# Staging the expert weights as bf16 in DRAM ahead of the expert stage, with less pipelining in four stages

**Profiler page.** The page is one execution under the profiler, slowest core; times in us unless marked ns, Lnnn a source line. Parts: engine busy times, 40 slices in busy tenths (PEclk is TensorE's granted clock), DMA queues, the critical chain, the costliest instruction groups (busy, mean ns, idle before and its releaser), DMA issues. The chain is left out here.

```text
span 12344.7 us, 114843 instructions; the slowest of 8 cores (12209.7 to 12344.7 us)
## 1 busy us (share of the span) xinstructions
PE 7606.8 (62%) x32944; PEld 3117.6 (25%) x32944; DVE 3884.8 (31%) x8513; ACT 2430.3 (20%) x5092; POOL 927.5 (8%) x1229
## 2 busy tenths in 40 slices
PE   3357668988988897655554553555555555555555
PEld 0122223333333342222221221222222222222221
DVE  3333334545545554312222330222222112222221
ACT  2112211211212121111111100222222212222221
POOL 1100000000000001111111001000000010000000
PEclk6567788988988998777776776666666666666665
DMA  3300022022112203332223222000000110000002
GB/s 104 68 23 27 17 53 41 21 39 39 33 29 41 41 22 60 48 77 75 75 75 89 43 44 50 1 1 1 1 1 1 25 17 1 1 1 1 1 1 28
DMA packets 262627, 404.68 MB, mean 33 GB/s; under 512 B 35320, under 2 KB 133944, under 8 KB 262016
## 3 DMA queue, kind: packets, MB, share of 16 engines
q0 software_dynamic: 108752, 203.87, 10.0%
q1 hardware_dynamic: 153264, 193.47, 5.2%
HBM read 349.38 MB, written 134.22 MB: 39 GB/s over the span
## 5 line engine op out<-in xcount | busy, mean ns | idle before, releaser
L290 PE MATMUL f_psU<-f_xs,f_wbuf 128*128 128x512 bf16 x8192 | 1912.5, 398 | 264.3 <-DMA f_wbuf<-f_w3t 140.2
L290 PE MATMUL f_psU<-f_hb,f_wbuf 128*128 128x512 bf16 x4096 | 1012.2, 405 | 308.1 <-ACT f_x2t L285 172.4
L290 PEld LDWEIGHTS f_psU<-f_xs,f_wbuf 128*128 128x128 bf16 x8192 | 823.0, 101 | 1354.6 <-issue 618.2
L294 PE MATMUL a_psT_bf<-a_identb_sb,a_qkp 128*128 128x128 bf16 (+1 forms) x1536 | 408.5, 266 | 934.0 <-ACT a_qp_fm L285 589.4
L285 ACT ACTIVATE f_x2t<-f_psU,f_b_sb 128x512 f32<-128x512 f32 x512 | 352.0, 688 | 2234.8 <-PE f_psU L290 786.3
L263 DVE CAST f_x<-f_psU 128x512 bf16<-128x512 f32 x512 | 354.2, 692 | 1279.9 <-PE f_psU L290 1279.9
L290 PEld LDWEIGHTS f_psU<-f_hb,f_wbuf 128*128 128x128 bf16 x4096 | 402.6, 102 | 934.1 <-issue 607.3
L285 ACT ACTIVATE a_qp_fm<-a_psT_bf 128x128 bf16<-128x128 bf16 (+1 forms) x1536 | 421.5, 274 | 867.4 <-PE a_psT_bf L294 867.4
L274 DVE TENSOR_REDUCE a_kmax<-a_psD 128x1 f32<-128x266 f32 x512 | 222.4, 434 | 994.9 <-PE a_psD L290 953.1
L274 DVE TENSOR_REDUCE a_col_a<-a_psD 128x1 f32<-128x266 f32 x512 | 222.5, 434 | 987.2 <-PE a_psT_bf L294 982.6
L290 PE MATMUL s_psA<-s_xn0b,s_sw 128*128 128x512 bf16 x1024 | 257.6, 397 | 445.8 <-DMA s_xn0b<-XN0B 357.1
(11 more groups left out here) (251 smaller groups left out, 9432.4 us busy)
## 6 DMA issues: line engine op xcount, KB each, us to landing
f_xn0b<-XN0B SPq DMA_DIRECT2D x512, 128.0 KB, 2.3
ln_xin<-x0f SPq DMA_DIRECT2D x64, 256.0 KB, 2.7
XN<-ln_xnf POOLq DMA_DIRECT2D x64, 256.0 KB, 5.2
ACC<-m_mo POOLq DMA_DIRECT2D x64, 256.0 KB, 2.3
f_wbuf<-f_w1t POOLq DMA_DIRECT2D x64, 256.0 KB, 4.1
f_wbuf<-f_w3t POOLq DMA_DIRECT2D x64, 256.0 KB, 4.1
f_wbuf<-f_w2t POOLq DMA_DIRECT2D x64, 256.0 KB, 4.1
ACC<-f_mo POOLq DMA_DIRECT2D x64, 256.0 KB, 4.2
```

The lines of the kernel that those rows point to most:

```text
L290: return self.emit(lambda: self.raw.matmul(out, lhsT, rhs, start=start, stop=stop), [lhsT, rhs], [out])
L294: return self.emit(lambda: self.raw.transpose(out, in_, ident), [in_, ident], [out])
```

**Starting point.**

- time, median of 2 runs: 12400.11 us (12385.76 to 12414.47)
- the profiled execution's own time: 12346.75 us
- its span, slowest core (core 5): 12344.7 us
- spans of the other cores: 12209.7 to 12336.4 us
- granted TensorE clock, mean of core 5: 0.732 of full speed
- PE busy: 7606.8 us (62%)
- DVE busy: 3884.8 us (31%)
- ACT busy: 2430.3 us (20%)
- GpSimd busy: 927.5 us (8%)
- stages on core 5, about: layernorm 0 to 490 us, mamba to 1610, moe to 5200, shared to 7000, rwkv and performer behind

**Task.**

```python
xn = _layernorm(x)                                     # x: (16, 2048, 1024)
x  = x + L0_attn(xn) + L0_ffn(xn)
xn = _layernorm(x)
x  = x + L1_attn(xn) + L1_ffn(xn)                      # performer, rwkv: not touched

def L0_attn(x):                                        # stage "mamba"
    xn = x * rsqrt(mean(x * x) + eps) * norm_w
    x_b, z = xn @ W1.T, xn @ W2.T
    xc = silu(causal_conv3(x_b, conv_w) + conv_b)
    delta = softplus(xc @ dw.T + db)
    B_bar = delta * (xc @ Bw.T + Bb)
    A_cum = clip(cumsum(delta * -softplus(A)), -20, 20)
    A_shift = concat(0, A_cum[:-1])
    h = exp(A_cum) * cumsum(B_bar * exp(-A_shift))     # 64 channels, along the tokens
    return ((h @ Cw.T + Cb + xc @ Dw.T + Db) * silu(z)) @ Wlast.T + x

def L0_ffn(x):                                         # 8 experts, top 2
    weights, idx = top_k(softmax(x @ gate_w.T), 2)
    xs = x[:, None, :] * weights[:, :, None]
    for e in range(8):                                 # stage "moe"; w1, w3, w2: 1024x1024 each
        h  = silu(xs @ w1[e].T + b1[e])
        y += sum(((h @ w2[e].T + b2[e]) * (xs @ w3[e].T + b3[e])) * (idx == e))
    return y + (silu(x @ sw1.T) * (x @ sw2.T)) @ sw3.T # stage "shared"
```

**Modification.** Six things change, all at once:

- The 24 expert matrices are converted from f32 to bf16 once, by 192 DMAs from DRAM to DRAM on the GpSimd queue: 48 behind the first layernorm's last stores, 144 behind mamba's last stores, each group ahead of that stage's barrier.
- `load_cls` in moe loads a matrix from there with one DMA of 2 MB on the SyncE queue, in the place of eight converting DMAs on the GpSimd queue.
- Mamba has no `front` and `back` any more: each chunk is emitted whole. The second buffers (`xcb2`, `zsf2`, `hb2`) and the two PSUM tiles `psY` are gone; the products of the old `back` go to `ps`. `zsf` becomes f32, and the squares get eight buffers for two.
- The first layernorm has two input buffers for four.
- The shared stage has two sets of input buffers (`tin`) for three; ACT's copy of the PSUM result (`zk`) is gone, and DVE adds from PSUM; the first add moves from GpSimd to DVE.
- The squares of the second layernorm get a buffer each, and are all emitted ahead of the sums.

```diff
-    xin_w = [st.enter_context(nc.sbuf_tensor(f"ln_xin{r}", [128, NJ * CHUNK], F32)) for r in range(4)]
+    xin_w = [st.enter_context(nc.sbuf_tensor(f"ln_xin{r}", [128, NJ * CHUNK], F32)) for r in range(2)]
     xnf_w = [st.enter_context(nc.sbuf_tensor(f"ln_xnf{r}", [128, NJ * CHUNK], F32)) for r in range(2)]
-    xin = [[xin_w[r][:, j * CHUNK:(j + 1) * CHUNK] for j in range(NJ)] for r in range(4)]
+    xin = [[xin_w[r][:, j * CHUNK:(j + 1) * CHUNK] for j in range(NJ)] for r in range(2)]
...
-    xcb2 = [[st.enter_context(nc.sbuf_tensor(f"m_xcb_{r}_{j}", [128, C], BF16)) for j in range(NJ)] for r in range(2)]
-    zsf2 = [[st.enter_context(nc.sbuf_tensor(f"m_zsf_{r}_{j}", [128, C], BF16)) for j in range(NJ)] for r in range(2)]
+    xcb = [st.enter_context(nc.sbuf_tensor(f"m_xcb_{j}", [128, C], BF16)) for j in range(NJ)]
+    zsf = [st.enter_context(nc.sbuf_tensor(f"m_zsf_{j}", [128, C], F32)) for j in range(NJ)]
...
-    psY = [st.enter_context(nc.psum_tensor(f"m_psY{i}", [128, C], F32)) for i in range(2)]
...
-    def front(gc):
...
-    def back(gc):
-        s, ch = divmod(gc, T // C)
-        sl = gc % 2
-        c0 = s * T + ch * C
-        for k in range(NJ):
-            Te.mm(psY[k % 2][:, :], cw_sb[:, k * 128:(k + 1) * 128], hb2[sl][:, :], start=True, stop=False)
-            for j in range(NJ):
-                Te.mm(psY[k % 2][:, :], dm(j, k), xcb2[sl][j][:], start=False, stop=(j == NJ - 1))
-            V.ts(yf[:, :], psY[k % 2][:, :], Cb_sb[:, k:k + 1], None, ALU.add)
-            V.tt(gb[k][:, :], yf[:, :], zsf2[sl][k][:, :], ALU.mult)
-        for k in range(NJ):
-            for j in range(NJ):
-                Te.mm(psY[k % 2][:, :], wl(j, k), gb[j][:, :], start=(j == 0), stop=(j == NJ - 1))
-            A_.act(mo[k % 2][:, :], psY[k % 2][:, :], AF.Copy)
-            G.dma(MAM[k * 128:(k + 1) * 128, c0:c0 + C], mo[k % 2][:, :], disjoint=True)
-
-    for gc in range(NG):
-        front(gc)
-        if gc > 0:
-            back(gc - 1)
-    back(NG - 1)
...
+    for s in range(SEQ_PER_CORE):
...
+        for ch in range(T // C):
...
+            A_.act(hb[:, :], h_t[:, :], AF.Copy)
+            for k in range(NJ):
+                Te.mm(ps[2 + k % 2][:, :], cw_sb[:, k * 128:(k + 1) * 128], hb[:, :], start=True, stop=False)
+                for j in range(NJ):
+                    Te.mm(ps[2 + k % 2][:, :], dm(j, k), xcb[j][:], start=False, stop=(j == NJ - 1))
+                V.ts(yf[:, :], ps[2 + k % 2][:, :], Cb_sb[:, k:k + 1], None, ALU.add)
+                V.tt(gb[k][:, :], yf[:, :], zsf[k][:, :], ALU.mult)
+            for k in range(NJ):
+                for j in range(NJ):
+                    Te.mm(ps[k % 2][:, :], wl(j, k), gb[j][:, :], start=(j == 0), stop=(j == NJ - 1))
+                mslot = k % 2
+                A_.act(mo[mslot][:, :], ps[k % 2][:, :], AF.Copy)
+                G.dma(MAM[k * 128:(k + 1) * 128, c0:c0 + C], mo[mslot][:, :], disjoint=True)
...
-        for j in range(NJ):
-            G.dma(wb[:, j * D:(j + 1) * D], src3d[e, j * 128:(j + 1) * 128, :])
+        L.dma(wb[:, :], WBF[cls][e, :, :])
...
-    tin_w = [st.enter_context(nc.sbuf_tensor(f"c_tin{r}", [128, nterm * C], F32)) for r in range(3)]
-    tin = [[tin_w[r][:, i * C:(i + 1) * C] for i in range(nterm)] for r in range(3)]
-    zk = [st.enter_context(nc.sbuf_tensor(f"c_zk{r}", [128, C], F32)) for r in range(2)]
+    tin_w = [st.enter_context(nc.sbuf_tensor(f"c_tin{r}", [128, nterm * C], F32)) for r in range(2)]
+    tin = [[tin_w[r][:, i * C:(i + 1) * C] for i in range(nterm)] for r in range(2)]
...
+        for k in range(2):
+            for i, t in enumerate(terms):
+                L.dma(tin[k][i], t[k * 128:(k + 1) * 128, c0:c0 + C])
         for k in range(NJ):
-            r = k % 3
+            r = k % 2
             for i in range(NI):
                 Te.mm(psA[k % 2][:, :], s3(i, k), g_w[:, i * C:(i + 1) * C], start=(i == 0), stop=(i == NI - 1))
-            A_.act(zk[k % 2][:, :], psA[k % 2][:, :], AF.Copy)
             xk = x1_w[:, k * C:(k + 1) * C]
-            Q.tt(xk, tin[r][0], tin[r][1], ALU.add)
+            V.tt(xk, tin[r][0], tin[r][1], ALU.add)
             for i in range(2, nterm):
                 V.tt(xk, xk, tin[r][i], ALU.add)
-            V.tt(xk, xk, zk[k % 2][:, :], ALU.add)
-            if k + 3 < NJ:
+            V.tt(xk, xk, psA[k % 2][:, :], ALU.add)
+            if k + 2 < NJ:
                 for i, t in enumerate(terms):
-                    L.dma(tin[(k + 3) % 3][i], t[(k + 3) * 128:(k + 4) * 128, c0:c0 + C])
+                    L.dma(tin[(k + 2) % 2][i], t[(k + 2) * 128:(k + 3) * 128, c0:c0 + C])
...
+            Q.tt(xsq[:, k * C:(k + 1) * C], xb16[:, k * C:(k + 1) * C], xb16[:, k * C:(k + 1) * C], ALU.mult)
         for k in range(NJ):
-            Q.tt(xsq2[k % 2][:, :], xb16[:, k * C:(k + 1) * C], xb16[:, k * C:(k + 1) * C], ALU.mult)
             Te.mm(ps_sum[0:1, :], ones_bf[:, 0:1], xb16[:, k * C:(k + 1) * C], start=(k == 0), stop=(k == NJ - 1))
-            Te.mm(ps_sq[0:1, :], ones_bf[:, 0:1], xsq2[k % 2][:, :], start=(k == 0), stop=(k == NJ - 1))
+        for k in range(NJ):
+            Te.mm(ps_sq[0:1, :], ones_bf[:, 0:1], xsq[:, k * C:(k + 1) * C], start=(k == 0), stop=(k == NJ - 1))
...
+    WBF = {c: nc.dram_tensor(f"WBF_{c}", [E, 128, NJ * D], BF16, kind="Internal").ap()
+           for c in ("w1", "w3", "w2")}
...
+            conv_jobs = []
+            for e in range(E):
+                for c, src in (("w1", hin["f_w1t"]), ("w3", hin["f_w3t"]), ("w2", hin["f_w2t"])):
+                    conv_jobs.append((c, e, src))
+
+            def emit_conv(P, G, jobs):
+                for c, e, src in jobs:
+                    for j in range(NJ):
+                        G.dma(WBF[c][e, :, j * D:(j + 1) * D], src[e, j * 128:(j + 1) * 128, :], disjoint=True)
+
             with ExitStack() as st:
                 emit_ln(P, engs, st, x0f, XN0, dst_b=XN0B, gw=hin["f_gwt"], sm_all=sm_all)
+                emit_conv(P, engs["G"], conv_jobs[:6])
             P.stage_barrier()
             with ExitStack() as st:
                 emit_mamba(P, engs, st, hin, XN0B, ACC0, dbg={} if debug else None)
+                emit_conv(P, engs["G"], conv_jobs[6:])
             P.stage_barrier()
             with ExitStack() as st:
-                emit_moe(P, engs, st, hin, sm_all, XN0B, ACC0, dbg={} if debug else None)
+                emit_moe(P, engs, st, hin, sm_all, XN0B, ACC0, WBF, dbg={} if debug else None)
```

More of the change, by code:

```diff
@@ L392, in emit_ln @@
         sl = ch % 2
-        s4 = ch % 4
         c0 = ch * CHUNK
         for j in range(NJ):
-            L.dma(xin[s4][j], src_hbm[j * 128:(j + 1) * 128, c0:c0 + CHUNK])
+            L.dma(xin[sl][j], src_hbm[j * 128:(j + 1) * 128, c0:c0 + CHUNK])
         for j in range(NJ):
-            A_.act(xb16[j][:], xin[s4][j], AF.Copy)
+            A_.act(xb16[j][:], xin[sl][j], AF.Copy)
             A_.act(xsq[j][:], xb16[j][:], AF.Square)
@@ L413, in emit_ln @@
         for j in range(NJ):
-            V.tt(xnf[sl][j], xin[s4][j], ps_r[:, :], ALU.mult)
+            V.tt(xnf[sl][j], xin[sl][j], ps_r[:, :], ALU.mult)
             V.tt(xnf[sl][j], xnf[sl][j], ps_mr[:, :], ALU.subtract)
@@ L494, in emit_mamba @@
     h_t = st.enter_context(nc.sbuf_tensor("m_h_t", [H, C], F32))
-    hb2 = [st.enter_context(nc.sbuf_tensor(f"m_hb{r}", [H, C], BF16)) for r in range(2)]
+    hb = st.enter_context(nc.sbuf_tensor("m_hb", [H, C], BF16))
     carryA = st.enter_context(nc.sbuf_tensor("m_carryA", [H, 1], F32))
@@ L498, in emit_mamba @@
     rms_row = st.enter_context(nc.sbuf_tensor("m_rms_row", [1, C], F32))
-    xsqb = [st.enter_context(nc.sbuf_tensor(f"m_xsqb_{j}", [128, C], BF16)) for j in range(2)]
+    xsqb = [st.enter_context(nc.sbuf_tensor(f"m_xsqb_{j}", [128, C], BF16)) for j in range(NJ)]
     psS = st.enter_context(nc.psum_tensor("m_psS", [1, C], F32))
@@ L515, in emit_mamba @@
     V.tt(Cb_sb[:, :], Cb_sb[:, :], Db_sb[:, :], ALU.add)
-    NG = SEQ_PER_CORE * (T // C)
-    def front(gc):
-        s, ch = divmod(gc, T // C)
-        sl = gc % 2
-        c0 = s * T + ch * C
[L523 to L526, removed]
-            for j in range(NJ):
-                V.memset(xbf[j][:, 0:2], 0.0)
-        for j in range(NJ):
-            L.dma(xn0b[sl][j], XN0[j * 128:(j + 1) * 128, c0:c0 + C])
-        for j in range(NJ):
[L532 to L537, removed]
-        for j in range(NJ):
-            V.stt(xn2b[j][:], xn0b[sl][j], normw[:, j:j + 1], psB[:, :], ALU.mult, ALU.mult)
-        if dbg is not None and gc == 0:
+    for s in range(SEQ_PER_CORE):
+        V.memset(carryA[:, :], 0.0)
+        V.memset(carryH[:, :], 0.0)
+        V.memset(acum_ext[:, 0:1], 0.0)
+        for j in range(NJ):
+            V.memset(xbf[j][:, 0:2], 0.0)
+        for ch in range(T // C):
+            gc = s * (T // C) + ch
+            sl = gc % 2
+            c0 = s * T + ch * C
+            for j in range(NJ):
+                L.dma(xn0b[sl][j], XN0[j * 128:(j + 1) * 128, c0:c0 + C])
```

(93 more changed lines are left out.)

**Outcome.** Run time went up by 1.9%.

| | before | changed |
|---|---|---|
| median of the timed runs | 12363.25 us (12248.08 to 12533.11, 10 runs) | 12569.19 us (12531.57 to 12800.23, 12 runs) |
| ratio, changed to before | 1 | 1.0194 (95%: 1.0151 to 1.0237) |
| profiled execution | 12346.75 us | 12543.22 us |

The changed kernel is slower by 1.9%. The medians of all runs stand 206 us apart and the fastest runs 283 us; in some executions one half of the chip has a lower clock and takes longer, and the ratio and the times compared in the experiments leave those out (so counted, the changed kernel's median is 12558.57 us).

What follows compares the result with a forecast made beforehand. The prediction took the stages to stand between barriers, so each adds its own change to the end: 290 - 200 + 35 + 70 = +195 us on 12400 us. It forecast 12600 us, range 12430 to 12850 us.

Steps and rivals of the forecast that it cites:

- Conversions: Behind first layernorm and mamba: 192 conversions exposed ahead of the barriers, 1.46 us each, +290 us after some overlap.
- Moe: Expert stage: 330 us of weight waits go, but late token loads expose about 15 us per expert change; net -200 us.
- The rival that PE would be held anyway: Expert change, token loads moved first: w2 load or DVE's order holds PE anyway; stage gains under 60 us.
- Mamba: Mamba: `back` groups now come behind PE's scan-chain wait, about +5 us for each of 8 chunks, +35 us, square buffers included.
- Shared stage: Shared stage: three serial `tin` loads, 9 us per k, set the pace; +9 us for each chunk, +70 us.
- The first layernorm's buffers: First layernorm: two input buffers still hold its 22 us of loads behind some 55 us of work; 0.
- The strongest way to the other side: Conversions run at 0.54 us each, about 105 us; moe gains full 330 us, shared loses little; about 12230 us.

**Why the prediction came out right, and where its terms were wrong.**

**The main cause.** The changed kernel takes 1.94% longer (ratio 1.0194, 1.0151 to 1.0237) because the 192 DMAs that convert the expert weights are issued when their stage's work is over and ahead of a barrier that waits for them. On core 0 of the traces this adds 114.7 us behind the first layernorm and 338.7 us behind mamba, 453 us in which no compute engine works; the expert stage gives back only 137 us. With the staging taken out and all else of the change kept, the ratio to the kernel before was 0.9963 (0.9921 to 1.0006). With all conversions kept, but the 144 of mamba issued 24 at a time inside its chunks, it was 0.9952 (0.9909 to 0.9996). So neither the conversions' traffic nor the four parts of the change that have nothing to do with the staging cost anything measurable in the whole: the place of the conversions does. In the last of these kernels the 48 conversions behind the layernorm still stood exposed, and their 115 us are about what the expert stage gives back.

**The forecast of +195 us, 12600 us, held; two of its larger terms were off in the same sense.** The forecast adds conversions, expert stage (moe), mamba and shared stage to +195 us. The medians moved by 206 us and ended at 12569 us. That is partly luck. The fastest runs of the two kernels stand 283 us apart, and core 0 of the traces shows +332 us. Core 5, whose clock before was lower (0.732), shows +187 us. And the errors cancel in part: by core 0 two terms were too low, by 163 us (conversions) and 63 us (moe), and two too high, by 18 us (mamba) and 81 us (shared).

**Conversions, forecast +290 us: the mechanism was right, the size was not; 453 us measured.** The forecast took 1.46 us for 256 KB of bf16, from 97 GB/s at a DMA share of 0.54 in a stretch of weight loads into SBUF. The changed kernel showed 2.42 us. Measured by themselves, 72 such loads into SBUF took 1.72 us each and 72 conversions from DRAM to DRAM 2.45 us each (1.49 to 1.72 and 2.35 to 2.53 us over the eight cores). The step that failed is to carry a rate from loads into SBUF over to copies whose result is written to DRAM as well: four kinds of copy, with 512 KB to 1 MB of DRAM traffic each, all ran at 304 to 329 GB/s of bytes read plus bytes written on the slowest core, and at 304 to 351 GB/s over all eight. The rest of the gap, 1.46 to 1.72, is the extrapolation from the share of time. The Trainium skill, HBM Reference, section "Specifications (TRN2)", gives an effective 358 GB/s per core, the share of two cores on one memory domain; the measured 304 to 351 GB/s, with all eight cores streaming, lie 2 to 15% under it. By that figure a conversion of 768 KB would be estimated at 2.2 us and 192 of them at 422 us, much nearer to the measured 453 than my 290. No run here had a single core streaming, so whether the cores share this limit stays open.

**Moe, forecast -200 us; -137 us on core 0.** With the conversions out and the old weight loads put back, but all else of the change kept, moe took 3546 to 3565 us on the eight cores, for 3427 to 3433 us changed: by this pair the gain is about 120 us. That PE's waits for weights go was right: 147.5, 134.5 and 37.8 us of them on core 0 before, none after. That the token loads would stand behind the w3 load on the in-order SyncE queue was right too, but I gave it 15 us for each change of expert, and the trace shows PE idle for 27.2 us. The failed step is where the stall acts. I counted from the start of the next expert's w1 phase; but DVE also works in order, and the scaling of the new tokens stands ahead of its work on the results of the running w2 phase. So PE already stops inside the w2 phase, after the four groups of eight matmuls that fit its two PSUM tiles and ACT's two buffers behind them (`f_x2t`, which DVE empties). DVE waited 25.0 us, then scaled for 6.3 us. With these token loads issued ahead of both weight loads the longest wait fell from 26.1 to 4.4 us, and core 5 did the `f_xs` matmuls in 3113.4 us for 3280.2 us. The rival that PE would be held anyway fell with that. Behind the 27 us of idle PE, eight matmuls took 3.57 us, where eight took 1.89 us in the next chunk. The granted clock was 1.00 in the 19 us ahead of the stop, when PE was busy throughout, 0.50 (the lower level, 1.2 GHz) in the first 5 us behind it, and 1.00 again from 13 us behind it on. So each such stop costs something beyond its own length.

**Mamba, forecast +35 us; +16.5 us.** PE's wait on the scan chain went from 55.1 us (8 waits of up to 8.1 us, for DVE) to 95.0 us (8 of up to 11.9 us, for ACT), 40 us more as forecast. But the square buffers, which I had only counted in, seem to have given back about 30 us; the step that was mis-sized is their share. Without the first chunk PE waited for squares 67.9 us before and 39.4 us after. The first chunk's wait is not mamba's own: it was 30.8 us before and 146.0 us after, and the 115 us between are the conversions behind the layernorm, which it contains; with the staging taken out it was 31.2 us. The buffers were not tried apart from the rest of mamba's change.

**Shared stage, forecast +70 us; -11.5 us.** The step that failed is the claim that three input loads of 3 us, 9 us for each k, set the pace with one buffer less. PE's waits on core 0, before:

```profile
PE s_psA L290 <- DMA s_xn0b<-XN0B: 362.6, 7, 57.6
...
PE c_ps_sq L290 <- POOL c_xsq L248: 81.0, 39, 33.9
...
PE c_ps_r L290 <- ACT c_row L285: 39.4, 7, 5.6
```

and after:

```profile
PE s_psA L290 <- DMA s_xn0b<-XN0B: 357.9, 7, 56.9
...
PE c_ps_r L290 <- ACT c_row L285: 73.4, 7, 12.1
PE s_psA L290 <- DVE c_x L248: 53.2, 24, 3.7
```

The columns are total us, times and longest us. PE now waits 53.2 us for DVE's adds from PSUM and 34 us more for the row statistics. But the wait for the squares, 81.0 us, is gone, since each has a buffer of its own and all precede the sums. I had given that part of the change nothing. The large wait for the next chunk's tokens did not move with one buffer less. These token loads stand on the SyncE queue behind the input loads and behind stores of the normalized tokens. With one buffer less that queue did wait longer for the adds that free the input buffers, 472.5 us for 416.5 us, but less for DVE's results to store, 379.7 us for 448.2 us, so the sum went from 865 to 852 us. Which of the two sets the pace was not tried. How the 53.2 us split between the buffers and the adds was not tried.

**The first layernorm's buffers, forecast 0, cost nothing:** its last stores begin at 470.3 us on core 0 of the changed kernel, at 470.6 us on core 0 of the kernel before.

**The strongest way to the other side**, conversions at the pace of their issue, 0.54 us each, is excluded: they are issued at 0.51 us each, but land at 2.42 us each.

**What to carry to other kernels.**

A one-time preparation by DMA costs what is left of it when the next barrier comes. Issue it in pieces inside a stage whose DMA engines are idle (0.13 here), not behind the stage's last store: the same 144 conversions cost 339 us there and nothing measurable within mamba. Price a DRAM-to-DRAM copy by the bytes it reads plus the bytes it writes. When loads move to another queue, list what stands behind them in its order, and what the consumer's in-order engine has behind that wait: 25 us of late loads stopped PE by way of DVE's order, not by their own data.

**What the runs showed that was not expected.**

- Converting costs nothing by itself: f32 to bf16 in DRAM (2.45 us) is cheaper than a plain f32 copy (3.19 us), and their ratio of 0.77 is near that of their DRAM bytes, 0.75.
- The GpSimd queue took 113 conversions at 0.51 us each without a pause and then stood for 194 us, with the DMA engines full all the while, before it took the last 31. The burst of 48 and the bursts of 72 were taken without such a pause.
- 339 us more of idle PE ahead of moe bought no clock there: with one expert converted, and this stretch at 16 us in the place of 353, moe ran at the same 0.94 and took 3431 us for 3433 us.
